# Taking the continuous-categorical dots out of the gram matmuls, with new work orders and a gather stream without its W1 wait

**Trace summary.** How to read it: one execution, slowest core, us unless ns; L and a number is a source line. 1 busy time by engine, 2 the same in 40 slices (tenths; PEclk the granted TensorE clock), 3 DMA queues, 4 the chain that set the end, 5 groups by cost and what they waited for, 6 DMA issues and landing times.

```text
span 820.8 us, 11960 instructions
## 1 busy us (share of the span) xinstructions
PE 772.4 (94%) x3775; PEld 633.6 (77%) x3775; DVE 516.7 (63%) x1601; ACT 487.0 (59%) x814; POOL 488.1 (59%) x451
## 2 busy tenths in 40 slices
PE   5768779999999999999999999999999999999995
PEld 1437568888878888888888888888778888888884
DVE  6336655757666576665766557675678556655668
ACT  2473856585765848567485764857658454545450
POOL 6757767777777777777777777777000244344332
PEclk9889989999999999999999999999999999999998
DMA  9999563756647566474664746546364210111000
GB/s 265 171 208 96 28 51 22 52 24 53 50 25 51 23 51 49 25 50 24 51 26 48 49 27 51 22 52 49 83 205 166 66 52 26 51 51 51 26 1 0
DMA packets 26231, 50.68 MB, mean 62 GB/s; under 512 B 10413, under 2 KB 10669, under 8 KB 26208
## 3 DMA queue, kind: packets, MB, share of 16 engines
q0 software_dynamic: 13344, 13.71, 37.4%
q1 hardware_dynamic: 10128, 27.97, 10.5%
q10 hardware_dynamic: 2736, 8.71, 2.6%
HBM read 41.96 MB, written 8.40 MB: 61 GB/s over the span
## 4 chain that ended last, share of the span: by engine, by line
PE 88%; DVE 5%; ACT 4%; DMA 1%; issue 1%; POOL 1%; ACTq 0%; DVEq 0%; POOLq 0%
PE acc L479 24%; PE acc L481 23%; PE acc L480 23%; PE tr L520 5%; PE tr L556 3%; PE gr L556 3%; PE tr L503 2%; PE gr L503 1%; DMA xb<-in_L_rec_emb_table,idx 1%; POOL xb L443 1%; ACT g_move L742 1%; ACT g_still L739 1%; DVE w_lo L997 1%; PE tr L660 1%; PE gr L660 1%
## 5 line engine op out<-in xcount | busy, mean ns | idle before, releaser
L443 POOL DMA_INDIRECT xb<-in_L_rec_emb_table,idx x416 | 419.4, 1008 | 153.4 <-issue 117.7
L479 PE MATMUL acc<-w_hi,x_hl 128*128 128x512 f32 x416 | 174.0, 418 | 11.0 <-DVE x_hl L983 7.2
L481 PE MATMUL acc<-w_hi,x_hl 128*128 128x512 f32 x416 | 165.0, 397 | 0.0
L480 PE MATMUL acc<-w_lo,x_hl 128*128 128x512 f32 x416 | 164.5, 396 | 0.0
L463 POOL TENSOR_TENSOR raw_lo<-raw_lo,raw_hi 128x1024 f32<-128x1024 f32 x14 | 33.5, 2390 | 161.1 <-ACT raw_lo L886 161.1
L742 ACT CAST g_move<-x_hl 64x384 fp32r<-64x384 f32 (+1 forms) x192 | 125.7, 655 | 2.2
L479 PEld LDWEIGHTS acc<-w_hi,x_hl 128*128 128x128 f32 x416 | 79.8, 192 | 31.0 <-DVE w_lo L997 7.1
L739 ACT CAST g_still<-x_hl 64x384 fp32r<-64x384 f32 (+1 forms) x96 | 101.1, 1053 | 2.1
L479 PE MATMUL acc<-w_hi 128*128 128x512 f32 x256 | 100.9, 394 | 0.0
L481 PE MATMUL acc<-w_hi,w_lo 128*128 128x512 f32 x256 | 99.7, 389 | 0.0
L480 PE MATMUL acc<-w_lo,w_hi 128*128 128x512 f32 x256 | 99.7, 389 | 0.0
(11 more groups left out here) (111 smaller groups left out, 1240.0 us busy)
## 6 DMA issues: line engine op xcount, KB each, us to landing
raw_lo<-in_L_rec_W SPq DMA_DIRECT2D x26, 512.0 KB, 7.1
h_scratch<-h_row ACTq DMA_DIRECT2D x16, 512.0 KB, 4.0
raw_hi<-h_scratch SPq DMA_DIRECT2D x16, 512.0 KB, 3.5
xb<-in_L_rec_emb_table,idx POOLq DMA_INDIRECT x416, 4.8
raw_hi<-in_L_rec_W SPq DMA_DIRECT2D x6, 512.0 KB, 7.7
raw_hi<-in_L_rec_b SPq DMA_DIRECT2D x1, 512.0 KB, 3.9
raw_hi<-in_L_rec_ln_g SPq DMA_DIRECT2D x1, 512.0 KB, 4.9
raw_hi<-in_L_rec_ln_b SPq DMA_DIRECT2D x1, 512.0 KB, 5.6
```

The lines of the kernel that those rows point to most:

```text
L443: nc.gpsimd.indirect_dma_start(out=xb[:, f * DIM:(f + 1) * DIM], out_offset=None, in_=emb, in_offset=bass.IndirectOffsetOnAxis(ap=idx[:, p ...
L479: nc.tensor.matmul(o, a, w, start=first, stop=False)
L480: nc.tensor.matmul(o, a, v, start=False, stop=False)
L481: return nc.tensor.matmul(o, b, w, start=False, stop=last)
```

**Old kernel.**

| | before |
|---|---|
| median of 3 runs | 823.24 us (822.87 to 826.25) |
| the profiled execution | 822.87 us |
| its span in the trace | 820.8 us |
| PE / DVE / ACT / POOL busy | 94% / 63% / 59% / 59% |
| granted TensorE clock | 0.98 of full |

**Computes.**

```python
cont_emb = emb_table[:13][None, :, :] * conts[:, :, None]
cate_emb = emb_table[cates]                       # 26 gathered rows
cc = jnp.concatenate([cont_emb, cate_emb], axis=1)
gram = jnp.einsum('bfd,bgd->bfg', cc, cc)
pairs = gram[:, ROWS, COLS]                       # upper triangle, 741 dots
X = jnp.concatenate([cont_emb.reshape(B, -1), cate_emb.reshape(B, -1), pairs], axis=1)
X = relu(layernorm(X @ W1 + b1, ln1_g, ln1_b))    # W1: 3237 x 1024
X = relu(layernorm(X @ W2 + b2, ln2_g, ln2_b))
logit = sigmoid(X @ Wout + bout)
```

**Change tried.** The dots of categorical rows with the 13 constant vectors now come out of the same gram matmuls. `g_move` gets five more slots (20 columns for each group of four samples: 13 vectors, and low parts of seven of them), so a gram matmul is 128x124 instead of 128x104. The low parts of the other six sit in rows of `g_still` that were zeros. `cont_cate`, `win` and their semaphores go. `take_dots` gets one more copy in each fill on ACT and on DVE (`cc_part`), DVE one more transpose (`turn_dots`), two additions and seven multiplications in another shape (`cate_features`). Samples are now laid out in another order in `conts_sb` and in the first feature tiles, so `factor_hi` and `factor_lo` write with a stride as the late ones already did. All four PE orders are new, and so are those of ACT and DVE. POOL's wait for W1's piece 9 is gone.

```diff
-STEADY = (0, 1, 2, "factor prev", "late prev", 3, "own 1", 13, 14, 4, 15, 16, 17, "own 2", 18, 5, "own 3", 6, 7, 8, "cont",
-          "gram 0", 9, "gram 1", 10, "gram 2", "gram 3", 11, "next 0", 12)
-FIRST = (0, 1, 2, 3, "v 3", "own 1", 4, 5, 6, "v 4", "own 2", 7, 8, "v 5", "own 3", 9, "cont", 10, "gram 0", 11,
-         "gram 1", "gram 2", "gram 3", 12, "next 0")
+STEADY = (0, "own 1", 1, 2, 3, "factor prev", 4, "late prev", 13, 14, 5, "own 2", 15, 16, 17, "own 3", 18, 6, 7,
+          "gram 0", 8, "gram 1", 9, "gram 2", 10, "gram 3", 11, "next 0", 12)
+FIRST = (0, 1, 2, 3, "own 1", 4, 5, 6, "v 4", "own 2", 7, 8, "v 5", "own 3", 9, 10, "gram 0", "gram 1", 11,
+         "gram 2", "gram 3", "next 0", 12)
+SECOND = (0, 1, 2, 3, "factor prev", "own 1", "late prev", 13, 4, 14, 5, 15, 6, "own 2", 16, 17, 18, 7, "own 3", 8, 9,
+          "gram 0", 10, "gram 1", "gram 2", "gram 3", 11, "next 0", 12)
+LAST = (0, "own 1", 1, 2, 3, "factor prev", 4, "late prev", 13, 14, 5, "own 2", 15, 16, "own 3", 17, 18, 6,
+        "gram 0", 7, "gram 1", 8, "gram 2", "gram 3", 9, 10, 11, 12, "factor")
...
+        def cc_part(q, half):
+
+            at = slice(half * P // 2, (half + 1) * P // 2)
+            banks = (gr, tr)[q % 2][at, :, 0:PER_FILL * WIDE].rearrange("p u (c w) -> p u c w", c=PER_FILL)
+            to = cc_dots[at, :, :].rearrange("p e (u j) -> p u j e", u=2)
+            return to[:, :, PER_FILL * q:PER_FILL * (q + 1), :], banks[:, :, :, SAMPLES * CATE:WIDE]
...
             gather(0, 0, first=True)
-            pool.wait_ge(w1_in[9], 16)
             gather(1, 1)
...
             for n in V_FIRST:
                 v_product(n)
+            v_product(3)
...
                 if last:
-                    transpose2(0, 0)
                     for kt in range(EK, KT):
+                        if kt == EK + 2:
+                            late(x)
+                            transpose2(0, 0)
                         done = k_tile(x, par, kt)
...
                 for s in range(2):
-                    last = nc.scalar.mul(dots_part(q, s), gram_part(q, s), 0.5)
-                last.then_inc(taken_act, 1)
+                    nc.scalar.mul(dots_part(q, s), gram_part(q, s), 0.5)
+                nc.scalar.copy(*cc_part(q, 0)).then_inc(taken_act, 1)
...
+            def turn_dots(x):
...
+                nc.vector.transpose(pairs[:, :, :], dots[:, :, :]).then_inc(pairs_done, 1)
+                nc.vector.transpose(cc_rows[:, :, :], cc_dots[:, :, :]).then_inc(cc_turned, 1)
...
                     split_group(x + 1, 0)
+                    turn_dots(x)
                     split_group(x + 1, 1)
+                    cate_features(x)
+                    cate_pairs(x)
+                    factor_lo(x)
                     gram_copies(x + 1, 0)
+                    late_features_lo(x)
+                    tail_features_lo(x)
                     cont_features(x + 1)
```

More of the change, by code:

```diff
@@ L510, in all_taken @@
                 pe.wait_ge(taken_dve, FILLS * x + FILLS)
[L512 to L522, removed]
             def factor(x):
@@ L545, in gram @@
                 elif q == 1:
-                    pe.wait_ge(cc_taken, x + 1)
+                    pe.wait_ge(ts_lo, NG * x + NG)
+                    if not first:
+                        pe.wait_ge(f_lo, x)
                 else:
@@ L591, in share @@
                     transpose_group(x, 3)
-                elif what == "cont":
-                    cont_cate(x, first)
-                elif what in ("v 3", "v 4", "v 5"):
+                elif what in ("v 4", "v 5"):
                     v_product(int(what[-1]))
@@ L739, in gram_copies, with move_copies @@
                     nc.scalar.copy(*still_part(0, n, of))
[L740 to L743, removed]
+            def move_copies(x, n, which=(0, 1, 2, 3)):
+                for m in which:
+                    last = nc.scalar.copy(*move_part(n, m // 2, m % 2))
+                if which[-1] == 3:
+                    last.then_inc(xg_hi, 1)
+            def gram_copies(x, n):
+                still_copies(x, n)
+                move_copies(x, n)
             def factor_hi(x):
                 act.wait_ge(f_trans, x + 1)
-                nc.scalar.copy(f_slots[:, 0, 0:FT, :].rearrange("p k b -> p (k b)"),
-                               tr[:, 1, 0:FT * P]).then_inc(f_hi, 1)
+                nc.scalar.copy(factor_view(0), factor_psum()).then_inc(f_hi, 1)
             def late_features_hi(x):
@@ L815, in iteration @@
             def iteration(x, par, first=False, last=False):
-                table = W1_FIRST if first else W1_SECOND if isinstance(x, int) and x == 1 else None
-                if table:
-                    w1_before("split 2", table)
+                second = isinstance(x, int) and x == 1
+                if second:
+                    w1_hi_part(16)
                 split_group(x, 2)
-                if table is W1_SECOND:
-                    w1_before("copies 1", table)
+                if first:
+                    move_copies(0, 0, (2, 3))
+                    w1_hi_part(9)
+                if second:
+                    w1_hi_parts(17, 18)
                 gram_copies(x, 1)
                 if first:
-                    copy_v()
-                    w1_before("split 3")
+                    w1_hi_part(10)
                 split_group(x, 3)
-                if table:
-                    w1_before("copies 2", table)
                 gram_copies(x, 2)
                 if first:
-                    w1_before("dots")
+                    w1_hi_part(11)
                 else:
@@ L837, in iteration @@
                     take_dots(x, q, first)
-                if not last:
-                    split_group(x + 1, 0)
-                factor_hi(x)
-                late_features_hi(x)
-                tail_features_hi(x)
-                if first:
-                    w1_before("next split 1")
-                if not last:
-                    split_group(x + 1, 1)
-                if not last:
-                    gram_copies(x + 1, 0)
+                if first:
+                    w1_hi_part(12)
+                    copy_v()
+                    split_group(1, 0)
+                    w1_hi_parts(13, 14, 15)
+                    factor_hi(0)
+                    split_group(1, 1)
+                    late_features_hi(0)
+                    still_copies(1, 0)
+                    tail_features_hi(0)
+                    move_copies(1, 0)
+                elif last:
+                    factor_hi(x)
+                    late_features_hi(x)
+                    tail_features_hi(x)
+                else:
+                    split_group(x + 1, 0)
+                    split_group(x + 1, 1)
+                    still_copies(x + 1, 0)
+                    factor_hi(x)
+                    move_copies(x + 1, 0, (0, 1))
+                    late_features_hi(x)
+                    move_copies(x + 1, 0, (2,))
+                    tail_features_hi(x)
+                    move_copies(x + 1, 0, (3,))
             iteration(0, 0, first=True)
@@ L951, in _ @@
             indices(1, 1)
-            step(nc.vector.memset(to_zero, 0.0))
+            step(nc.vector.memset(parts[:, 128:192], 0.0))
             step(nc.vector.memset(vbd[:, :, :], 0.0))
```

230 lines of the change are left out of this document (130 added, 100 removed).

**Forecast.** PE was taken as the bound, busy 772.4 of 820.8 us. Start -4, thirteen rounds -20.8 (33.2 us a tile), last tile +1.6 and rest +0.2 gave a 797.8 us span, so 800 us, range 795 to 805 (chance 0.54).

**Effect.** New time over old: 0.969, so faster.

The changed kernel takes 799.64 us (median of 12 runs, 798.42 to 802.67) beside 825.85 us for the kernel before on the same chip: a ratio of 0.969, 95% interval 0.9671 to 0.9709. The forecast was 800. Between these medians lie 26.2 us. The forecast counted 23 from a median of 823.24, and the two profiled executions (822.87 and 799.7) lie 23.2 apart.

What follows compares the result with a forecast made beforehand.

Steps and rivals of the forecast that it cites:

- wider gram: Steady tile on PE: 32 gram matmuls going from 104 to 124 columns cost between nothing and 0.29 us, taken as +0.15.
- takes: Gram fills: one more copy each on ACT and DVE, 0.45 us, covered mid-tile but delaying "next 0" by +0.2 us.
- Gram 0: Steady tile: gram 0 waits for ACT's last gram copies, 4.2 us against 4.1 of k-tiles on PE, +0.1.
- k-tile 13: Steady tile: it waits for the strided feature split, about 2.0 us behind `factor` against 1.8 of cover, +0.2.
- POOL: Gathers: POOL needs 33.65 us a tile against PE's 33.2, but its 13 us lead loses only 6, so no wait.
- rival (a): Gathers: POOL sets the pace at 33.65 us a tile, +5.9, giving 806 us; chance 0.12.
- The start: Up to tile 2's "next 0": -0.9 to tile 1's, then -3.1, together -4 us, bounded by 0 and -9.
- The last tile: Up to the second layer: -2.30 of matmuls against new waits at gram 0, k-tile 13 and W2's split, net +1.6 us.
- (b): Rounds: PE runs without the new waits, 32.6 us a tile and 2 less at the ends, 790 us; chance 0.15.
- (c): Start: W1 comes later still as gathers hold the DMA engines, PE stands at k-tiles 9 to 12, 804 to 807; chance 0.10.
- Rival (d): Gram fills: the scattered PSUM copy costs far more, each extra us delaying "next 0" 4 us a tile; slower, chance 0.05.
- Rival (e): Steady tile: the removed 2.30 us comes back whole through ACT's late chain own 2 - own 3 - gram 0, 821 us; chance 0.04.

Runs made afterwards that it cites:

- experiment 11: Changed kernel without the two copies taking the cont-cate dots out of each fill, and with the gram 104 columns wide again: 801.67 us, ratio 0.9729.
- experiment 7: Changed kernel with k-tile 5 issued ahead of 13 and 14, other fillings in the last tile's order, one W1 split moved: 801.21 us, ratio 0.9724.
- experiment 10: Changed kernel without the two copies that take the cont-cate dots out of each fill, gram still 124 columns: 802.62 us, ratio 0.9752.
- the first control: The changed kernel itself, run again unaltered beside other variants on one chip: 803.82 us.
- Experiment 1: Changed kernel with POOL's wait for W1's piece 9 put back between its two gathers: 810.22 us, ratio 0.9813.
- experiment 2: Kernel before with only POOL's wait for W1's piece 9 taken out: ratio 1.0003.
- experiment 6: Changed kernel with POOL's wait put back and, from tile 2 on, 24 instead of 26 gathers a tile: 800.3 us, ratio 0.9701.
- the second control: The changed kernel itself, run once more unaltered beside a later group of variants on one chip: 798.79 us, ratio 0.9694.
- Experiments 4: Changed kernel with the copy of the cont-cate dots cut into four on both ACT and DVE: 808.07 us, ratio 0.9782.
- experiment 3: Kernel before with 1 instead of 12 cont-cate matmuls, orders, widths and copies as before: 807.17 us, ratio 0.9788.

**Why the prediction was right, and where its steps missed.**

**The round** was forecast at 33.2 and is 33.2, from terms that were partly wrong and balance. They are measured here from the start of one matmul to the start of the next, as a matmul's end is modelled. The matmuls removed take 2.31 us to the start of gram 0 in the kernel before (forecast -2.30).

The *wider gram* was put at +0.15 and is 0 between k-tiles (experiment 11). It is not seen either where two fills stand directly behind one another, as in the last tile of experiment 7, with 124 columns:

```profile
577.38 1.01 PE L565 MATMUL gr<-g_move,g_still 128*128 128x124 f32 x8
578.22 1.06 PE L565 MATMUL tr<-g_move,g_still 128*128 128x124 f32 x8
```

That is 0.84 us for eight, where the earlier trace rows had 0.83 with 104 columns.

The *takes* were put at 0.45 us and take 0.44. At "next 0" the matmul before stands 0.24 us ahead when nothing is waited for, here without copies (experiment 10), then in the changed kernel:

```profile
378.12 0.40 PE L500 MATMUL acc<-w_hi,x_hl 128*128 128x512 f32 x1
378.36 0.63 PE L522 MATMUL tr<-ident,xb 128*128 128x128 f32 x4
...
383.04 0.40 PE L500 MATMUL acc<-w_hi,x_hl 128*128 128x512 f32 x1
383.74 0.63 PE L522 MATMUL tr<-ident,xb 128*128 128x128 f32 x4 [0.31 <-DVE cc_dots L1117]
```

So 0.46 us are lost, and in the kernel before, where the same step is 331.83 - 331.33 = 0.50, it was 0.26: +0.2 as forecast, though both waits were put too high, at 0.6 and 0.4. *Gram 0* costs 0.14 (forecast 0.1): it starts 0.04 us later than the other fills and takes 0.94 instead of 0.84. *k-tile 13* costs 0.26 (0.2): its first matmul comes 0.29 us behind the last transpose, where in the kernel before a k-tile came there after 0.03. These make -1.71, and the round fell by 1.60: about 0.1 is left that the sum did not have. A part of it is that a k-tile right behind a fill takes 0.07 us more to its second matmul, and one more of them stands there now.

**POOL** was the step that was half right. The prediction had its tile at 33.65 us and a lead of 13 us that loses 6, so no wait. The pace is 33.83. These are tile 3's last gather and the transposes that want it, then the same of tile 15:

```profile
152.11 0.95 POOL L463 DMA_INDIRECT xb<-in_L_rec_emb_table,idx  x1 [0.30 <-PE tr L522]
170.23 0.49 PE L522 MATMUL gr<-ident,xb 128*128 128x128 f32 x3
...
558.07 0.94 POOL L463 DMA_INDIRECT xb<-in_L_rec_emb_table,idx  x1 [0.31 <-issue]
567.34 0.49 PE L522 MATMUL gr<-ident,xb 128*128 128x128 f32 x3
```

From issue to need it is 18.1 us at tile 3, as the prediction's numbers have it (51.2 - 33.65 = 17.6), and 9.3 at tile 15: 8.9 are lost, not 6: 0.63 a round instead of 0.45, and one k-tile, by which the last order wants them earlier. What landing takes grew too, to a median of 6.6 us from 540 us on and at most 7.9, where the prediction had 5; in the first control it was up to 9.5. So the lead ends at nothing: PE's waits in the changed kernel were none, or 0.9 us at the last tile. The forecast of no wait held by a narrow margin. The same step also forgot that the removed wait is a part of that lead: it said of the wait that "nobody waited for tile 1's first gathers", and gave its removal no gain, only a cost in W1's rate. Experiment 1 shows what it is worth in this kernel: a ratio of 0.9813 instead of 0.969 to 0.975, some 5 to 10 us; experiment 2 that in the kernel before it was worth nothing. Had the wait stayed, rival (a), 806, would have been nearer than the forecast. That POOL's row of 0.94 us is not the whole of a gather is seen in the page too: the data landed 5.7 us (median) after issue. The Trainium skill ("Perfetto Trace Analysis", DMA Instruction — SWDGE (GPSIMD)) says that such a row ends with the descriptors, not with the data; by that rule, the trace agrees.

**The start** was forecast at -4 and was 117.50 - 121.80 = -4.3. Its two halves missed: "next 0" of tile 1 came at 70.94 (forecast 72.5), and the round behind it took 46.56 us (forecast 45.3). "next 0" of tile 2 came at 118.41 and 122.67 in the two controls, so the agreement is luck: the start scatters by more than the step's size. The price for W1 was the step's weak term. W1's pieces do land later without the wait: from 30 to 120 us the median from issue to landing is 16.4 us in the changed kernel and 7.3 in experiment 1, 16.6 in experiment 2 and 9.8 in the kernel before. But "v 5" does not show it: it came at 55.27 without the wait and 58.41 or 55.68 (experiment 6) with it, in the old kernel at 51.90 without and 53.50 with it. That it came 1.8 us later than in the kernel before is thus no effect of the removed wait.

**The last tile** was forecast at +1.6 and is 49.82 - 48.01 = +1.8, with the waits named: 1.79 at k-tile 13 (forecast 2.1) and 1.50 before the second layer (2.0). But the terms that the prediction names there, -2.30 + 1.0 + 2.1 + 2.0 - 2.3, make +0.5 and not +1.6. A part of the missing 1.1 is in the trace as waits that it did not name, 0.29 us at "factor" and 0.39 at k-tile 16. So the size agrees better than its working.

**Rivals (b) and (c).** The waits that (b) leaves out are there. What (c) describes, nothing gained up to tile 2 and 804 to 807 us, is how one profiled execution looks: the second control's, 804.85 us with tile 2's "next 0" at 122.67. Its cause was not looked for.

**Rival (d)** had its mechanism wrong. It said that each us on a take delays "next 0" by 4 us a tile. Experiments 4 and 10 give 0.16 for 0.14 and 0.49 for 0.44, so 1.1 a round; a k-tile between the fills lets ACT and DVE catch up. That slope was measured up to a copy of 0.57 us. By an estimate it holds while a take (1.54 us) fits between two fills (2.28), which leaves room for 0.7 us more, 12 us in all: at 0.84 us a copy the gain would not be gone. No run shows what comes beyond.

**Rival (e)**, ACT's chain, is real in the old order: experiment 3 gains 1.0 us a round where the eleven matmuls removed take 2.1, and the rest comes back as waits for ACT and DVE. The new orders, copies included, are 33.78 - 33.2 = 0.6 us a round faster than that kernel.

What stays open: how much of the 0.6% between the controls is the chip and how much the start, and why single gathers take up to 2.1 us on POOL, which makes its 33.83 out of 26 x 1.25 = 32.5. Open too is what the last tile would gain from an order that covers its 1.8 us wait, since experiment 7's did not.

**What to carry to other kernels.**

When the bounding engine's round is shortened, compare the new round with what every other engine needs when it waits for no one, pauses before its instructions included; busy shares hide it (POOL's 61% here is a full engine). If that engine is slower by a little, the run is saved only by its lead, and a wait at the start that looked free then costs a part of its length at the end. A longer copy between two fills costs once where other work stands between the fills; count the exposed ones. And moving a k-tile helps only if it stands between the work that is waited for and the place of the wait.

**What the runs showed of the hardware that had not been expected.**

- The gram matmul's 104 or 124 columns make no difference, neither between k-tiles (2.28 and 2.29 us for a fill and a k-tile) nor where 16 stand in a row (0.83 and 0.84 us for eight).
- Four copies of 64 x 40 numbers out of PSUM take 0.57 us on DVE, one of 64 x 160 takes 0.43: cutting a copy up cost 0.05 us a cut.
- The granted clock differs between executions at one place. Right after the 1.79 us wait at k-tile 13 the changed kernel's first profile kept 1.00 (2.4 GHz) from 590 to 594 us; the first control, after the same wait, had 0.57 there, mostly the lower level of 1.2 GHz, and needed 602.63 - 588.98 = 13.65 us from k-tile 13 to the second layer instead of 599.49 - 587.43 = 12.06. In experiment 6 it was 0.71 from 589 to 593 us, and 13.61 us were needed: that is why its end is 51.40 us in the table.
